# A four-layer graph network on one core: comparisons and spline products cut into pieces between the scans

**Profile.** One profiled execution on the slowest core, in us unless ns is written; L12 is line 12 of the kernel. 1 busy time (PEld: TensorE's weight loads), 2 busy tenths in 40 slices (PEclk: granted clock), 3 DMA queues, 4 the chain that ended last, 5 costly groups with the idle time before them and its releaser, 6 DMA issues. The chain is left out here.

```text
span 17971.4 us, 114808 instructions
## 1 busy us (share of the span) xinstructions
PE 4845.5 (27%) x21245; PEld 4171.0 (23%) x21245; DVE 7409.4 (41%) x26251; ACT 2996.0 (17%) x11093; POOL 13318.2 (74%) x13021
## 2 busy tenths in 40 slices
PE   9932222222210000000000000000002767677774
PEld 8932222222200000000000000000001555555553
DVE  4533333333346666666662222222222444444443
ACT  0000000000034444444430000000001222222221
POOL 2667777777767777777777777777777777777776
PEclk9965555555555555555555555555555666767665
DMA  0011111111134444444441111111111222222221
GB/s 22 16 36 40 39 39 39 40 39 40 35 112 120 119 120 119 119 119 120 120 113 24 27 28 27 27 28 27 28 27 35 68 68 62 68 65 68 65 65 40
DMA packets 629020, 1084.13 MB, mean 60 GB/s; under 512 B 245714, under 2 KB 358583, under 8 KB 628083
## 3 DMA queue, kind: packets, MB, share of 16 engines
q0 software_dynamic: 466288, 676.83, 16.3%
q1 hardware_dynamic: 162554, 405.67, 6.2%
HBM read 789.59 MB, written 291.47 MB: 60 GB/s over the span
## 5 line engine op out<-in xcount | busy, mean ns | idle before, releaser
L166 POOL DMA_INDIRECT spln_rows<-spline_rows,spln_idx x3125 | 3326.5, 1064 | 1019.8 <-issue 951.5
L166 POOL DMA_INDIRECT gcn_rows<-node_rows,gcn_idx x2825 | 3066.3, 1085 | 861.1 <-issue 861.1
L166 POOL DMA_INDIRECT attn_rows<-att_rows,attn_idx x3125 | 2954.3, 945 | 971.5 <-issue 952.1
L166 POOL DMA_INDIRECT edge_mlp_rows<-mlp_rows,edge_mlp_idx x3125 | 2952.9, 945 | 952.4 <-issue 952.4
L982 DVE TENSOR_TENSOR_SCAN gcn_running<-g_keep,gcn_running,gcn_rows 128x25 f32<-128x25 f32 x4000 | 719.7, 257 | 2630.8 <-DMA gcn_rows<-node_rows,gcn_idx 2630.8
L1093 ACT ACTIVATE spln_halves<-spln_rows,spln_coef 128x96 f32<-128x96 f32 x6250 | 1716.0, 359 | 0.0
L566 PE MATMUL gcn_counts<-gcn_hot 128*125 128x100 bf16 x3125 | 840.9, 440 | 2896.9 <-DVE gcn_hot L559 2896.9
L566 PEld LDWEIGHTS gcn_counts<-gcn_hot 128*125 128x125 bf16 x3125 | 811.4, 357 | 2924.3 <-DVE gcn_hot L559 2924.3
L476 PE MATMUL carry_ps<-g_ident,g_tail 128*32 128x128 f32 (+1 forms) x4 | 1.5, 384 | 4325.0 <-PEq L1078 4312.6
L1248 DVE TENSOR_SCALAR attn_score<-attn_rows 128x25 f32<-128x25 f32 x125 | 24.3, 194 | 2760.1 <-DMA attn_rows<-att_rows,attn_idx 2760.1
L1484 DVE TENSOR_TENSOR edge_mlp_hid<-edge_mlp_hid_ps,edge_mlp_rows 128x320 f32<-128x320 f32 x625 | 294.5, 484 | 2084.1 <-PE edge_mlp_hid_ps L1429 1135.5
(11 more groups left out here) (293 smaller groups left out, 11644.1 us busy)
## 6 DMA issues: line engine op xcount, KB each, us to landing
run<-attn_running SPq DMA_DIRECT2D x125, 425.0 KB, 2.5
fill_rows<-gcn_zero_slot SPq DMA_DIRECT2D x125, 400.0 KB, 3.1
run<-gcn_running SPq DMA_DIRECT2D x125, 400.0 KB, 2.4
spln_rows<-spline_rows,spln_idx POOLq DMA_INDIRECT x3125, 2.8
run<-spln_running SPq DMA_DIRECT2D x125, 400.0 KB
attn_rows<-att_rows,attn_idx POOLq DMA_INDIRECT x3125, 2.3
edge_mlp_first_rows<-fill_rows SPq DMA_DIRECT2D x125, 400.0 KB, 4.2
edge_mlp_attr<-in_edge_attr SPq DMA_DIRECT2D x125, 400.0 KB, 4.9
```

Of the source, the lines that this page charges most:

```text
L166: pool.indirect_dma_start(rows[:, b, t, :], None, table, bass.IndirectOffsetOnAxis(ap=idx[:, b, t:t + 1], axis=0)).then_inc(gathered[b], 16)
```

**Timings so far.**

| what | value |
|---|---|
| time, median of 3 runs | 17981.2 us (17980.15 to 17988.94) |
| span of the profiled execution | 17971.4 us |
| GpSimd busy | 13318.2 us, 74% |
| VectorE busy | 7409.4 us, 41% |
| TensorE matmuls busy | 4845.5 us, 27% |
| ScalarE busy | 2996.0 us, 17% |
| DMA over the span | 60 GB/s |

**Reference program.**

```python
# layer 0 (GCN), after a two-layer encoder that gives h0
s = concat([src, loop]); d = concat([dst, loop])
deg_out = segment_sum(ones, s); deg_in = segment_sum(ones, d)
norm_src = rsqrt(clip(deg_out, 1.0)); norm_dst = rsqrt(clip(deg_in, 1.0))
m = (h0 * norm_src[:, None])[s]
agg = segment_sum(m, d)
h1 = relu(agg * norm_dst[:, None] @ Wg + bg)
return h0 + h1

# layer 1 (spline convolution)
p = clip(pseudo, 0.0, 1.0)                      # 400000 x 2
b = maximum(1.0 - abs(p[:, :, None] - grid) * 2, 0.0)
basis = einsum('ea,eb->eab', b[:, 0], b[:, 1])  # 9 weights for each edge
messages = einsum('ek,ei,kio->eo', basis, x[row], weight)
out = zeros.at[col].add(messages) / maximum(degree, 1.0)[:, None]
return out + x @ root_w.T + root_b
```

**Modification.** GCN: the two comparisons of a slot (125 and 100 steps) become nine comparisons of 25 steps, each issued after every third scan of the slot, in the same order of slots, but behind the wait for the gathered rows instead of ahead of it. The early comparisons of the first slot become five and four pieces between the scans of that slot, and the product and the reduction that give `factor` become three and four pieces between the scans of the third and the fourth slot. Spline: the product with the second coefficient is done for each slot's five columns, and the scans of one iteration are spread over 20 places between the operations of the next iteration; the copy of the carried row comes ahead of the sums, and the last iteration's scans follow the loop.

```diff
--- before.py
+++ after.py
@@ -42,6 +42,10 @@
 CJ = NJ // CHUNKS
 ROOT_AT = 2
 GROUPS = CJ // GJ
+PIECE = 25
+HIGH_PIECES = NP // PIECE
+PIECES = (NP + NJ) // PIECE
+PER = 3
 BIG = 1e38
 MAGIC = 12582912.0
 EPS = 1e-5
@@ -941,47 +945,84 @@
                 chain(dve.tensor_scalar(g.pen[:, :], g.keep[:, :], BIG, -BIG, ALU.mult, ALU.add))
                 chain(dve.tensor_copy(g.first_dst[:, :], g.dst_i[:, 1:2]))
 
+                def mark_piece(i, b, k, piece):
+
+                    digit = spread(g.high[:, None, bass.ds(i * (SLOTS * T) + b * T, T)], [P, PIECE, T])
+                    if piece >= HIGH_PIECES:
+                        digit = spread(g.low[:, None, bass.ds(i * (SLOTS * T) + b * T, T)], [P, PIECE, T])
+                    step = piece % HIGH_PIECES * PIECE
+                    return dve.tensor_tensor(hot[:, k, piece * PIECE:(piece + 1) * PIECE, :],
+                                             g.steps[:, step:step + PIECE, :], digit, ALU.is_equal)
+
+                def early_high_piece(i, q):
+
+                    return dve.tensor_tensor(hot_high[:, q * PIECE:(q + 1) * PIECE, :],
+                                             g.steps[:, q * PIECE:(q + 1) * PIECE, 0:EARLY],
+                                             spread(early_high[:, None, bass.ds(i * EARLY, EARLY)], [P, PIECE, EARLY]),
+                                             ALU.is_equal)
+
+                def early_low_piece(i, q):
+
+                    return dve.tensor_tensor(hot_low[:, q * PER:(q + 1) * PER, :],
+                                             spread(g.steps[:, 0:NJ, 0][:, None, :], [P, PER, NJ]),
+                                             spread(early_low[:, bass.ds(i * EARLY + q * PER, PER)][:, :, None],
+                                                    [P, PER, NJ]), ALU.is_equal)
+
+                def pick_piece(q):
+
+                    flat = hot_low[:, q * LANES:(q + 1) * LANES, :].rearrange("p t j -> p (t j)")
+                    return dve.tensor_tensor(flat, pick_ps[:, q, 0:LANES * NJ], flat, ALU.mult)
+
                 @repeat(dve, LOOPS)
                 def _(i):
                     for b in range(SLOTS):
                         at = i * (SLOTS * T) + b * T
                         k, n = nth_use(i, b, HOT_GCN)
-                        wait(dve, used[k], n)
-                        mark(dve, hot, k, g.steps, g.high, g.low, at).then_inc(marked[k], 1)
-                        if b == 0:
-
-                            dve.tensor_tensor(hot_high[:, :, :], g.steps[:, :, 0:EARLY],
-                                              spread(early_high[:, None, bass.ds(i * EARLY, EARLY)], [P, NP, EARLY]),
-                                              ALU.is_equal).then_inc(high_ok, 1)
-                            dve.tensor_tensor(hot_low[:, :, :],
-                                              spread(g.steps[:, 0:NJ, 0][:, None, :], [P, EARLY, NJ]),
-                                              spread(early_low[:, bass.ds(i * EARLY, EARLY)][:, :, None],
-                                                     [P, EARLY, NJ]), ALU.is_equal).then_inc(low_ok, 1)
+                        wait(dve, gathered[b], (i + 1) * (16 * (T - EARLY if b == SLOTS - 1 else T)))
+                        wait(dve, stored[b], i * 16)
+                        before = (b - 1) % SLOTS
+                        wait(dve, scanned[before], i + 1 if b else i)
                         if b == SLOTS - 1:
 
-                            dve.wait_ge(low_ok, i + 1)
-                            dve.wait_ge(picked, i + 1)
-                            dve.tensor_tensor(hot_low[:, :, :].rearrange("p (k t) j -> p k (t j)", t=LANES),
-                                              pick_ps[:, :, 0:LANES * NJ],
-                                              hot_low[:, :, :].rearrange("p (k t) j -> p k (t j)", t=LANES),
-                                              ALU.mult).then_inc(masked, 1)
-                            dve.wait_ge(masked, i + 1)
-                            dve.tensor_reduce(factor[:, :], hot_low[:, :, :], AX.X, ALU.add).then_inc(factor_ok, 1)
                             dve.wait_ge(factor_ok, i + 1)
                             dve.wait_ge(early_in, (i + 1) * 16)
                             dve.tensor_tensor(rows[:, b, 0:EARLY, :], rows[:, b, 0:EARLY, :],
                                               spread(factor[:, :, None], [P, EARLY, D]),
                                               ALU.mult).then_inc(scaled, 1)
                             dve.wait_ge(scaled, i + 1)
-
-                        wait(dve, gathered[b], (i + 1) * (16 * (T - EARLY if b == SLOTS - 1 else T)))
-                        wait(dve, stored[b], i * 16)
-                        before = (b - 1) % SLOTS
-                        wait(dve, scanned[before], i + 1 if b else i)
+                        wait(dve, used[k], n)
                         for f in range(D):
                             last = dve.tensor_tensor_scan(
                                 running[:, b, :, f], g.keep[:, bass.ds(at, T)], rows[:, b, :, f],
                                 running[:, before, T - 1, f:f + 1], ALU.mult, ALU.add)
+
+                            if b == 0 and f % 3 == 0 and f // 3 < HIGH_PIECES:
+                                early = early_high_piece(i, f // 3)
+                                if f // 3 == HIGH_PIECES - 1:
+                                    early.then_inc(high_ok, 1)
+                            if b == 0 and f % 3 == 0 and 0 <= f // 3 - HIGH_PIECES < EARLY // PER:
+                                early = early_low_piece(i, f // 3 - HIGH_PIECES)
+                                if f // 3 - HIGH_PIECES == EARLY // PER - 1:
+                                    early.then_inc(low_ok, 1)
+                            if f % 3 == 1 and f // 3 < PIECES:
+                                piece = mark_piece(i, b, k, f // 3)
+                                if f // 3 == PIECES - 1:
+                                    piece.then_inc(marked[k], 1)
+                            if b == 2 and f % 3 == 2 and f // 3 < EARLY // LANES:
+                                if f // 3 == 0:
+                                    dve.wait_ge(low_ok, i + 1)
+                                    dve.wait_ge(picked, i + 1)
+                                piece = pick_piece(f // 3)
+                                if f // 3 == EARLY // LANES - 1:
+                                    piece.then_inc(masked, 1)
+                            if b == 3 and f % 3 == 2 and f // 3 < EARLY // PER:
+                                q = f // 3
+                                if q == 0:
+                                    dve.wait_ge(masked, i + 1)
+                                piece = dve.tensor_reduce(factor[:, q * PER:(q + 1) * PER],
+                                                          hot_low[:, q * PER:(q + 1) * PER, :], AX.X, ALU.add)
+                                if q == EARLY // PER - 1:
+                                    piece.then_inc(factor_ok, 1)
                         last.then_inc(scanned[b], 1)
                 dve.wait_ge(scanned[SLOTS - 1], LOOPS)
                 chain(dve.tensor_copy(g.tail[:, 0:D], running[:, SLOTS - 1, T - 1, :]))
@@ -1069,10 +1110,11 @@
         halves = m.sb("halves", [P, SLOTS, T1, 2, 3 * D])
         third, part = m.sb("third", [P, 2, T1, 3 * D]), m.sb("part", [P, T, 3 * D])
         msg3, msg, running = m.sb("msg3", [P, T, 3, D]), m.sb("msg", [P, T, D]), m.sb("running", [P, 2, T, D])
+        gaps = 4 * SLOTS
         place = m.sb("place", [P, EPP + T, 2])
         coef = m.sb("coef", [P, T, 2, 3])
-        placed, link, scanned, stored, based, halved = (
-            m.sem(n) for n in ("placed", "link", "scanned", "stored", "based", "halved"))
+        placed, link, scanned, stored, based, halved, thirds, carried = (
+            m.sem(n) for n in ("placed", "link", "scanned", "stored", "based", "halved", "thirds", "carried"))
         idx_ready, gathered, slot_free = (m.sems(n) for n in ("idx_ready", "gathered", "slot_free"))
 
         with nc.Block() as block:
@@ -1132,35 +1174,60 @@
                 dve.wait_ge(placed, 16)
                 basis(0)
 
-                @repeat(dve, LOOPS1)
-                def _(i):
-                    chain.loop(i, 2 * SLOTS + 1 + 3 + 2 + 1)
-                    wait(dve, based, i + 1)
+                def scan(n, gap):
+
+                    for f in range(gap * D // gaps, (gap + 1) * D // gaps):
+                        last = dve.tensor_tensor_scan(
+                            running[:, 0, :, f], g.keep[:, bass.ds(n * T, T)], msg[:, :, f],
+                            running[:, 1, T - 1, f:f + 1], ALU.mult, ALU.add)
+                    if gap == gaps - 1:
+                        last.then_inc(scanned, 1)
+
+                def body(i, first=False, second=False):
+                    chain.loop(i, 2 * SLOTS + 1 + 3 + 1)
+                    dve.wait_ge(based, i + 1)
```

(51 more changed lines are left out.)

**Effect.** Run time went down by 1.1%.

The changed kernel takes 17783.0 us against 17985.0 us: 202 us less, a ratio of 0.9888 with a 95% interval of 0.9874 to 0.9902. It is faster by 1.1%, the interval lying clear of 1, and within the range given, but by little more than half of the forecast 361 us.

The account below looks back on a forecast made before the run. GpSimd's gathers were taken to bound both stages, held by long VectorE operations. From 17981 us, minus 250 (GCN), minus 120 (spline), plus 10 (later last counts) gave 17621 us; predicted 17620, range 17460 to 17810 us.

Parts of the forecast that it names:

- That gathers bound both stages, and are held by VectorE: GCN and spline stages: GpSimd's gathers set the pace, long VectorE operations hold them at their start; at most 768 us to return.
- GCN, forecast 250 us: GCN stage: with comparisons cut to 625 elements, the gathers' excess falls from 396 to about 145 us, a gain of 250 us.
- 145 us of excess: GCN stage: what remains of 396 us if every second gather waits about 0.3 us during nine pieces, 0.9 us per slot.
- That the scans between the pieces let GpSimd through: GCN stage: scans do not hold GpSimd; a piece holds about 0.37 us and three scans (0.54 us) follow it.
- Spline, forecast 120 us faster: Spline stage: cutting the 2.66 us product removes 266 us of holds, short operations take back 145 us; gain 120 us.
- 2.1 x 125 = 266 us: Spline stage: the 2.1 us hold at the 2.66 us product goes away 125 times, 266 us.
- 145 us for the short operations' new meetings: Spline stage: twenty short operations spread over the iteration meet more gathers, taking back 145 us.
- The rival to the other side: Both stages: short operations each meet a gather, spline loses 150 us, GCN gains nothing; 18130 us; chance of slower 0.06.
- The 10 us for the later last counts: End of the GCN stage: its last counts now come after its last scans, about 10 us lost.

**Why the prediction came out right in direction and forecast nearly twice the gain.**

The main cause of the measured 202 us: GpSimd's gathers set the pace of both stages, and a gather that starts while VectorE runs a comparison, an addition or a product with both inputs in SBUF waits at least until that operation ends. In the GCN stage the change cut such operations from 1.83 and 1.50 us to 0.48 us, and the gathers' busy time fell from 3066.3 to 2787.5 us. In the spline stage it cut one of 2.66 us, but left twenty short ones in a rhythm that meets the gathers, and their busy time rose from 3326.5 to 3410.2 us.

- **That gathers bound both stages, and are held by VectorE:** right. The span fell by 192 us, the gathers' busy time in the two stages by 195 us.
- **GCN, forecast 250 us, measured 279:** right in size. Each slot's two comparisons were cut into nine pieces. About every second gather within the pieces was to wait some 0.3 us, leaving 145 us of excess; (987 - 945) ns x 2825 = 119 us were left. By the trace the nine pieces of a slot hold 2.3 gathers, of the six that start among them, by 0.26 us each. With the comparisons whole and in one place between the scans the kernel took 18003 us and its GCN gathers 246 us more than in the changed kernel, so cutting and spreading them gives most of the 279 us.
- **That the scans between the pieces let GpSimd through:** not shown. With the nine pieces in a row ahead of the scans, right behind a wait, the kernel took 17713 us, 70 us less than with the scans between them: there a gather got through at the end of a piece though the next had already begun, and the pieces were over sooner. But with two whole comparisons behind scans a gather was held through both (3.33 us), and in the changed kernel the pieces stand behind scans too. Whether they need the scans between them at that place stays open.
- **Spline, forecast 120 us faster, measured 84 us slower:** the step that failed. The end of the long hold, at the 2.66 us product, was rightly put at 2.1 x 125 = 266 us (265 us by the trace), but 145 us for the short operations' new meetings was far too little: 266 + 84 = 350 us. Of these, 212 us are holds at the product, the rest mostly at the first addition, at the multiplication with the first coefficient and at the addition behind the five slots. I had taken the meetings as if they fell at random. At the product they don't: a gather released at the end of the first addition is followed by the next 0.81 + 0.30 = 1.11 us later, and VectorE needs three scans of 0.18 us and an addition of 0.56 us, 1.10 us, from there to the product. So the product starts with the gather, and the gather waits the whole 0.5 us; 402 gathers of 1.4 to 1.6 us stand there, and none of that length was in the stage before. The changed kernel holds a counter-check: in one slot of five, four scans in place of three stand between the first addition and the product; the product then starts some 0.18 us after a gather, and in these 124 slots it held none. Two runs show the same. With the same operations but all scans behind the product, the kernel took 17537 us, 246 us less than the changed kernel. With one small input of the product in PSUM, it took 17383 us, 400 us less, and a product that began with a gather left it at 0.95 us.
- **The rival to the other side** (many short operations each meet a gather, and the spline stage loses 150 us) named what happened there, at half of its price; its second half, a GCN stage that gains nothing, did not come.
- **The 10 us for the later last counts:** right in size. The pause between the last GCN gather and the first spline gather grew by 7 us (247.1 to 253.9 us).
- **That the time fell into the range, 17460 to 17810 us:** in part luck. The spline term was off by 204 us, and had the GCN stage given no more than the forecast 250 us, the time would have been about 17812 us, just outside.

The Trainium skill, in SBUF — State Buffer under "Who interferes with whom", states that a VectorE instruction with two SBUF inputs contends with a GpSimd instruction that reads SBUF, and one with at most one SBUF input, outside the two-port modes, does not; the trace agrees for this product, 1.47 us against 0.95 us with two inputs and with one. The same section reports a probe in which tensor_tensor did not stall a DMA; here it does stall indirect gathers, which took 3.67 us in place of 0.94 behind two comparisons, and the measurement decides.

**What to carry to other kernels.**

Where GpSimd's indirect gathers set the pace, look at the gathers whose duration stands out and at which VectorE operation ended just before them (here 0.81 us ahead of a gather's end): the cost is the time that is left of that operation, or of the row that it stands in, when a gather starts. Cutting it into pieces helps, but then the order decides: work out the time from a release to the next gather (here 1.11 us) and see that no piece starts there. Better still, for an operation with two inputs in SBUF, is to take one of them from PSUM, after which the product held nothing here: 75 values copied in each iteration were worth 400 us, twice the whole change. Whether the spline product still needs to be cut then was not tried.

**What was not expected of the hardware.**

A gather that waits behind two long comparisons gets through between them or not, depending on what ran ahead: after VectorE had stood at a wait, it was held to the end of the first (1.65 us, mean of the stage 998 ns); when VectorE came from scans without a stop, to the end of both (3.33 us, mean 1074 ns; the kernel before, 3.67 us and 1085 ns). In both cases the second comparison had begun some 0.08 us before the first ended. All 124 gathers on each side behaved so, also those that started equally far (0.9 to 1.1 us) into the first comparison, and in the fifth slots a stop of 0.24 us ahead of the pair was enough. That the order does this is shown by the two runs; by what mechanism stays open. In the first slot of 24 of the 25 iterations of the kernel before, where four comparisons followed the scans in a row, a gather was held through all four, until 3008.23 + 6.37 - 0.81 = 3013.79:

```profile
3008.23 6.37 POOL L166 DMA_INDIRECT gcn_rows<-node_rows,gcn_idx  x1 [0.30 <-issue]
...
3011.57 2.26 DVE L956 TENSOR_TENSOR gcn_hot_low<-f_steps,gcn_early_low 128x1200 f32<-128x1200 bf16 x1
```

Scans, which also have two inputs in SBUF, hold next to nothing: gathers beside 32 scans of 0.18 us each took 0.94 to 1.06 us.
